# Two relus of image 1 on VectorE, narrow tables behind the third shift, mixer copies at the end of layer 3

## The edit

Image 1's relus of layers 2 and 3 (`a2[:, 1]`, `x4[:, 1]`) go from ScalarE to VectorE, the first as two instructions. The narrow tables (four small sets of matmuls for the mixer) go from ahead of the fold to behind the third shift and into bank 7. VectorE's mixer copies go from ahead of layer 3 to behind its own maps. One `keep_warm` matmul goes ahead of the third shift and one ahead of `q1`; the bias rows of both images now come together, in banks 2 and 7. The two semaphores of the position table's expansion become one.

```diff
@@ -301,7 +301,7 @@
 
         def mixed(b):
 
-            return PB[:, 4 * b + 3, 0:2 * (C2 + C4)].rearrange("p (h n) -> p h n", h=2)
+            return PB[:, 2 + 5 * b, 0:2 * (C2 + C4)].rearrange("p (h n) -> p h n", h=2)
 
         def spread_at(k):
 
@@ -414,7 +414,7 @@
             pool.tensor_copy(inside(xp, 0), rows(x_raw[:, 0])).then_inc(pad_pool, 1)
             pool.wait_ge(pad_pool, 2)
             pool.wait_ge(gate_dve, 1)
-            expand(pool.tensor_copy, SPANS_ACT, WS).then_inc(spans_pool, 1)
+            expand(pool.tensor_copy, SPANS_ACT, WS).then_inc(spans_ready, 1)
             for t in (vbd, hid, a1x, t2p):
                 pool.memset(t[:], 0.0).then_inc(zeroed, 1)
             pool.wait_ge(mask_in, 16)
@@ -456,7 +456,8 @@
                 pool.tensor_copy(shift2[:, :, P1 * g:P1 * g + P1], raw2[0:KX * P1, P1:P1 + KX * P1].rearrange("p (t o) -> p t o", t=KX)).then_inc(wide_pool, 1)
             pool.tensor_scalar(q_bias, col("bq"), float(C) ** -0.5, None, ALU.mult).then_inc(ffw_pool, 1)
             half = W // 2
-            pool.wait_ge(x4_act, B)
+            pool.wait_ge(x4_act, 1)
+            pool.wait_ge(x4_dve, 1)
             pool.tensor_tensor(point(0, 1, half), columns(1, 0, half - 1), columns(1, 1, half), ALU.subtract).then_inc(wv_pool, 1)
             pool.tensor_scalar(point(0, 0, 1), columns(1, 0, 1), -1.0, None, ALU.mult).then_inc(wv_pool, 1)
             pool.tensor_tensor(point(3, 0, half - 1), columns(0, 1, half), columns(0, 0, half - 1), ALU.subtract).then_inc(wv_pool, 1)
@@ -495,7 +496,7 @@
                                    ident[lo:lo + WT, lo:lo + WT].rearrange("k (x y) -> k y x", x=WS)[:, ::-1, ::-1], ACT.Copy, scale=16.0).then_inc(keys_act, 1)
 
             act.wait_ge(gate_dve, 1)
-            expand(act.copy, 0, SPANS_ACT).then_inc(spans_act, 1)
+            expand(act.copy, 0, SPANS_ACT).then_inc(spans_ready, 1)
             act.preload_act_table_set("sigmoid_and_others")
             act.wait_ge(tab_pe, 1)
             act.activation(ptab[:, :], PB[0:WS * SIDE, 3, 0:NH * WS], ACT.Sigmoid).then_inc(tab_act, 1)
@@ -671,18 +672,16 @@
             act.wait_ge(t2_dve, 1)
             second_units(1, slice(None))
             second_units(None, slice(None))
-            for b in range(B):
-                act.wait_ge(fold2_pe, b + 1)
-                act.activation(a2[:, b], PB[0:P1, 5 + b, 0:PX], ACT.Relu, bias=bn(bn_bias, 1, 0, P1), scale=bn(bn_nscale, 1, 0, P1)).then_inc(a2_act, 1)
+            act.wait_ge(fold2_pe, 1)
+            act.activation(a2[:, 0], PB[0:P1, 5, 0:PX], ACT.Relu, bias=bn(bn_bias, 1, 0, P1), scale=bn(bn_nscale, 1, 0, P1)).then_inc(a2_act, 1)
             act.wait_ge(c3_pe, 1)
             act.copy(t3[:, 0:PX], PB[:, 0, 0:PX]).then_inc(t3_act, 1)
             act.wait_ge(halves_dve, 3)
             act.wait_ge(t3_dve, 1)
             for _, o, i in layer_units(3, SCALAR):
                 distance(PB[:, 0:B, 0:PX], n3a[:, o:o + 1], i)
-            for b in range(B):
-                act.wait_ge(sum3_dve, b + 1)
-                act.activation(x4[:, b], sum3[:, b], ACT.Relu, bias=bn(bn_bias, 2)).then_inc(x4_act, 1)
+            act.wait_ge(sum3_dve, 1)
+            act.activation(x4[:, 0], sum3[:, 0], ACT.Relu, bias=bn(bn_bias, 2)).then_inc(x4_act, 1)
 
 
             act.wait_ge(mix_dve, 4)
@@ -821,10 +820,13 @@
                 dve.tensor_tensor(half_w2[:, :].rearrange("p (g s) -> p g s", g=GR), half8.rearrange("p (g s) -> p g s", g=GR),
                                   w2_sum[:, :].unsqueeze(1).to_broadcast([C, GR, OS]), ALU.mult).then_inc(halves_dve, 1)
 
-            def halves_third():
+            def third_inputs():
 
                 own.mark(dve.tensor_scalar(n3a[:, :], w3a, -0.5, None, ALU.mult))
-                own.link(dve.tensor_reduce(shift3_sum[:, :], raw2[0:P1, P1 + KX * P1:RAWW], AX.X, ALU.add))
+                own.mark(dve.tensor_reduce(shift3_sum[:, :], raw2[0:P1, P1 + KX * P1:RAWW], AX.X, ALU.add))
+                dve.wait_ge(fold2_pe, 2)
+                own.link(dve.tensor_scalar(a2[:, 1], PB[0:P1, 6, 0:PX], bn(bn_nscale, 1, 0, P1), bn(bn_bias, 1, 0, P1), ALU.mult, ALU.add))
+                dve.tensor_scalar(a2[:, 1], a2[:, 1], 0.0, None, ALU.max).then_inc(a2_dve, 1)
                 own.link(dve.tensor_scalar(half_t3[:, :], half32[0:P1], shift3_sum[:, :], None, ALU.mult))
                 dve.tensor_tensor(half_w3[:, :], half32, w3a, ALU.mult).then_inc(halves_dve, 1)
 
@@ -929,9 +931,9 @@
                 dve.wait_ge(narrow_in, 16)
                 dve.tensor_copy(mix[:, 0:C2], p1).then_inc(mix_dve, 1)
                 dve.wait_ge(fold_pe, 1)
-                dve.tensor_tensor(mix[:, C2:C2 + C4], q2[:, 0:C4], PB[:, 3, 0:C4], ALU.mult).then_inc(mix_dve, 1)
-                dve.tensor_copy(mix_row[:, C2:C2 + C4], PB[0:1, 3, C4:2 * C4]).then_inc(mix_dve, 1)
-                dve.tensor_copy(twice[:, :], PB[:, 3, 2 * C4:2 * C4 + 3]).then_inc(mix_dve, 1)
+                dve.tensor_tensor(mix[:, C2:C2 + C4], q2[:, 0:C4], PB[:, 7, 0:C4], ALU.mult).then_inc(mix_dve, 1)
+                dve.tensor_copy(mix_row[:, C2:C2 + C4], PB[0:1, 7, C4:2 * C4]).then_inc(mix_dve, 1)
+                dve.tensor_copy(twice[:, :], PB[:, 7, 2 * C4:2 * C4 + 3]).then_inc(mix_dve, 1)
 
             def distance(src, w, i):
                 if i >= DVE_SLOTS:
@@ -989,21 +991,24 @@
             summed(dve, 2)
             for b in range(B):
                 dve.tensor_copy(parts[:, b], PB[:, 4, PX * b:PX * b + PX]).then_inc(parts_dve, 1)
-            halves_third()
-            mixer()
+            third_inputs()
             dve.wait_ge(c3_pe, 2)
             dve.tensor_copy(t3[:, PX:2 * PX], PB[:, 1, 0:PX]).then_inc(t3_dve, 1)
             dve.wait_ge(t3_dve, 1)
             dve.wait_ge(t3_act, 1)
             for _, o, i in layer_units(3, VECTOR):
                 distance(t3[:, :], w3a[:, o:o + 1], i)
+            mixer()
             summed(dve, 3)
             for b in range(B):
                 dve.scalar_tensor_tensor(sum3[:, b], PB[:, 3, PX * b:PX * b + PX], bn(bn_nscale, 2), x3[:, b], ALU.mult, ALU.add).then_inc(sum3_dve, 1)
+            dve.wait_ge(sum3_dve, B)
+            dve.tensor_scalar(x4[:, 1], sum3[:, 1], bn(bn_bias, 2), 0.0, ALU.add, ALU.max).then_inc(x4_dve, 1)
 
 
             dve.wait_ge(zeroed, 14)
-            dve.wait_ge(x4_act, B)
+            dve.wait_ge(x4_dve, 1)
+            dve.wait_ge(x4_act, 1)
             dve.tensor_tensor(point(1), columns(1), columns(0), ALU.add).then_inc(wv_dve, 1)
             dve.tensor_tensor(point(2), columns(1), columns(0), ALU.subtract).then_inc(wv_dve, 1)
             for b in range(B):
@@ -1142,9 +1147,7 @@
             local(range(0, 4))
             for x in range(WS):
                 if x == 0:
-                    pe.wait_ge(spans_act, 1)
-                if x == SPANS_ACT:
-                    pe.wait_ge(spans_pool, 1)
+                    pe.wait_ge(spans_ready, 2)
                 ins = mm(PB[0:WS * SIDE, 3, 0:NH * WS].rearrange("p (s g h x) -> p x g s h", s=2, g=RG // 2, x=WS)[:, x], spans[:, x].rearrange("p k r -> p (k r)"), cw2,
                          start=True, stop=True, skip_group_check=True)
             ins.then_inc(tab_pe, 1)
@@ -1389,24 +1392,22 @@
             pe.wait_ge(t2_dve, 1)
             second_sums(1, range(TAPS))
             gather(2)
-            mm(PB[:, 3, 0:C4], bn(bn_scale, 4, 0, C4).to_broadcast([C4, C]), ident[0:C4, 0:C4], start=True, stop=True, tile_position=(0, 0))
-            mm(PB[0:P1, 3, C4:2 * C4], bn(bn_bias, 4, 0, C4).to_broadcast([C4, P1]), ident[0:C4, 0:C4], start=True, stop=True, tile_position=(0, 0), skip_group_check=True)
-            for b in range(B):
-                to = PB[C2 * b:C2 * b + C2, 3, 2 * C4:2 * C4 + 3]
+            for b in range(B):
+                pe.wait_ge(parts_dve, 1 + b + 1)
+                mm(PB[0:P1, 5 + b, 0:PX], fold[:, 0:P1], parts[:, b], start=True, stop=True).then_inc(fold2_pe, 1)
+            keep_warm(2, 1)
+
+            for b in range(B):
+                pe.wait_ge(a2_dve if b else a2_act, 1)
+                mm(PB[:, b, 0:PX], shift3, a2[:, b], start=True, stop=True).then_inc(c3_pe, 1)
+            mm(PB[:, 7, 0:C4], bn(bn_scale, 4, 0, C4).to_broadcast([C4, C]), ident[0:C4, 0:C4], start=True, stop=True, tile_position=(0, 0))
+            mm(PB[0:P1, 7, C4:2 * C4], bn(bn_bias, 4, 0, C4).to_broadcast([C4, P1]), ident[0:C4, 0:C4], start=True, stop=True, tile_position=(0, 0), skip_group_check=True)
+            for b in range(B):
+                to = PB[C2 * b:C2 * b + C2, 7, 2 * C4:2 * C4 + 3]
                 mm(to[:, 0:2], ident[0:C2, 0:C2], small[0:C2, 15:22:6], start=True, stop=True, tile_position=(0, C2 * b), skip_group_check=True)
                 ins = mm(to[:, 2:3], ident[0:C2, 0:C2], col("p1b", 0, C2), start=True, stop=True, tile_position=(0, C2 * b), skip_group_check=True)
             ins.then_inc(fold_pe, 1)
-            for b in range(B):
-                pe.wait_ge(parts_dve, 1 + b + 1)
```

(31 more changed lines are left out.)

## The program it belongs to

```python
def adder_conv(x, w, ...):            # out = -sum |patch - w|
    return -jnp.sum(jnp.abs(pf - wr), axis=-1)      # for every output channel wr
# block 2, P = 32 channels inside
h = relu(bn1(adder_conv(shift_conv(x, w1s), w1a)))              # layer 1: 128 -> 32
h = relu(bn2(adder_conv(shift_conv(h, w2s, pad=1), w2a, pad=1)))# layer 2: 32 -> 32, 3x3
x = relu(bn3(adder_conv(shift_conv(h, w3s), w3a)) + x)          # layer 3: 32 -> 128
# block 3
q = relu(bn(q1 @ x)); q2 = relu(bn(q2 @ q)); ...                # 128 -> 64 -> 32 channels
# then attention in channel space, a 3x3 fusion convolution, relu
```

## Baseline

| | before |
|---|---|
| time, median of 3 runs | 160.19 us |
| the profiled execution: its time, its span | 161.01 us, 158.6 us |
| spans of the cores | 157.8 to 158.7 us |
| granted TensorE clock | 0.998 to 1.000 |
| busy: TensorE, VectorE, ScalarE, GpSimd | 95%, 79%, 62%, 15% |
| narrow tables on TensorE | 96.80 to 97.64 us |
| last sum of layer 3 ends, `sum3` starts | 132.06, 132.14 us |
| `gate` expanded for the position table: ScalarE, GpSimd end | 8.36, 8.15 us |

### Profiler output for the unedited kernel

One profiled execution on the slowest core, in us unless ns is written; L12 is line 12 of the kernel. 1 busy time (PEld: TensorE's weight loads), 2 busy tenths in 40 slices (PEclk: granted clock), 3 DMA queues, 4 the chain that ended last, 5 costly groups with the idle time before them and its releaser, 6 DMA issues.

```text
span 158.6 us, 3467 instructions; the slowest of 8 cores (157.8 to 158.7 us)
## 1 busy us (share of the span) xinstructions
PE 150.6 (95%) x1371; PEld 95.6 (60%) x1371; DVE 125.7 (79%) x327; ACT 97.6 (62%) x223; POOL 24.6 (15%) x49
## 2 busy tenths in 40 slices
PE   6899699899999999999999999999999999999993
PEld 2577466366797888655664544345555455658771
DVE  1995568999698999938998995799999995425782
ACT  3987368653134332648698972799999992422270
POOL 6485150740000004000000000000000003520000
PEclk9999999999999999999999999999999999999999
DMA  5921499000000000000000000000000000000001
GB/s 116 218 56 45 125 241 303 26 4 0 4 0 0 4 0 0 0 0 4 0 2 4 0 0 0 4 2 0 0 4 0 2 0 4 0 2 0 0 0 66
DMA packets 2407, 4.90 MB, mean 31 GB/s; under 512 B 469, under 2 KB 1367, under 8 KB 2391
## 3 DMA queue, kind: packets, MB, share of 16 engines
q1 hardware_dynamic: 2113, 4.42, 10.5%
q10 hardware_dynamic: 278, 0.27, 0.6%
HBM read 4.36 MB, written 0.32 MB: 30 GB/s over the span
## 4 chain that ended last, share of the span: by engine, by line
PE 77%; DVE 9%; DMA 6%; ACT 4%; issue 1%
PE PB L1301 19%; PE PB L1291 15%; PE PB L1267 10%; PE PB L1428 4%; DMA postab<-ptab 2%; DVE prob L858 2%; DMA pos_rows<-postab 2%; PE PB L1279 2%; DMA early_pack<-in_early 2%; PE PB L1333 2%; PE PB L1131 2%; PE PB L1489 2%; PE PB L1261 1%; ACT prob L541 1%; PE PB L1069 1%
## 5 line engine op out<-in xcount | busy, mean ns | idle before, releaser
L942 DVE TENSOR_SCALAR prob<-t,adder_pack 128x512 f32<-128x512 f32 (+1 forms) x86 | 33.0, 463 | 0.1
L634 ACT ACTIVATE products<-PB,n3a 128x512 f32<-128x512 f32 x52 | 30.2, 882 | 0.6 <-DVE t L995 0.6
L1301 PE MATMUL PB<-prob,adder_pack 128*32 128x512 f32 x152 | 29.8, 596 | 0.0
L1301 PE MATMUL PB<-products,adder_pack 128*32 128x512 f32 x104 | 29.8, 601 | 0.0
L1291 PE MATMUL PB<-prob,adder_pack 128*32 128x256 f32 (+1 forms) x134 | 21.8, 491 | 0.0
L942 DVE TENSOR_SCALAR prob<-t2p,adder_pack 128x512 f32<-128x512 f32 (+1 forms) x57 | 19.8, 422 | 0.8 <-PE PB L1291 0.7
L1291 PE MATMUL PB<-products,adder_pack 128*32 128x256 f32 (+1 forms) x80 | 20.0, 489 | 0.0
L634 ACT ACTIVATE products<-t2p,n2a 128x512 f32<-128x512 f32 (+1 forms) x34 | 18.4, 625 | 2.4 <-DVE t2p L985 1.4
L1267 PE MATMUL PB<-x2p,ffw 128*128 128x256 f32 x72 | 17.4, 382 | 0.0
L1301 PEld LDWEIGHTS PB<-prob,adder_pack 128*32 128x32 f32 x152 | 12.8, 108 | 5.9 <-issue 2.1
L1267 PEld LDWEIGHTS PB<-x2p,ffw 128*128 128x128 f32 x72 | 13.1, 189 | 1.7
(11 more groups left out here) (284 smaller groups left out, 263.9 us busy)
## 6 DMA issues: line engine op xcount, KB each, us to landing
ffw<-in_dw SPq DMA_DIRECT2D x2, 576.0 KB, 7.4
late_pack<-in_late SPq DMA_DIRECT2D x1, 864.0 KB, 8.2
adder_pack<-in_adder SPq DMA_DIRECT2D x1, 407.5 KB, 7.5
attn_pack<-in_attn SPq DMA_DIRECT2D x1, 386.0 KB, 5.6
ffn_pack<-in_ffn SPq DMA_DIRECT2D x1, 320.0 KB, 4.2
depth_pack<-in_depth SPq DMA_DIRECT2D x1, 274.0 KB, 6.2
x_raw<-in_x SPq DMA_DIRECT2D x2, 128.0 KB, 2.7
pos_rows<-postab SPq DMA_DIRECT2D x1, 256.0 KB, 3.5
```

The costliest lines, as they stand in the source:

```text
L634: act.activation(slot[:, 0:PX] if len(src.shape) == 2 else slot, src, ACT.Abs, bias=bias, scale=0.5).then_inc(unit_act, 1)
L942: dve.tensor_scalar(slot[:, 0:PX] if len(src.shape) == 2 and src.shape[-1] == PX else slot, src, w, None, ALU.max).then_inc(unit_dve, 1)
L1301: ins = mm(PB[P1 * j:P1 * j + P1, 3], sel32[:, P1 - 1 - u % P1:2 * P1 - 1 - u % P1], slot, start=False, stop=False, tile_position=(0, P1 * ...
```

## A guess before measuring

VectorE and ScalarE, making layer 3's distance maps, were taken to set that layer's end, and TensorE to be the chain behind it. Terms of 0.45 + 0.3 = 0.75 us off 160.19 us gave 159.4 us, range 159.0 to 159.95.

## Timing with the edit

The kernel now needs 1.6% more time.

The changed kernel takes 162.72 us (median of 4 executions, 162.29 to 163.11) against 160.19 us before; the ratio is 1.0165 with a 95% interval of 1.0131 to 1.0199. It is slower by 2.5 us, where 159.4 us (159.0 to 159.95) was forecast.

What follows compares the result with a forecast made beforehand.

Steps and rivals of the forecast that it cites:

- its sums of layer 3 start about 0.25 us later: Layer 3's start on TensorE: 0.46 us lost waiting for `parts`, 0.27 us saved by one dummy matmul fewer.
- its spare 2 us: TensorE in layer 3: the 2 us to spare in 29.74 us should absorb its start about 0.25 us later.
- The way to the other side: Layer 3: TensorE paces it, slots fill and stall the makers, VectorE's two instructions are slower; 160.6 us; slower given 0.06.
- The makers of maps set the end of layer 3: Layer 3: VectorE and ScalarE, making 128 distance maps, hardly idle; their start, 0.4 to 0.55 us earlier, sets its end.
- 0.6 us had been put down: Ahead of layer 3: VectorE's relu of image 1, two instructions, estimated at 0.6 us together, ending near 99.0.
- Behind layer 3 the chain gets 0.3 us shorter: Behind layer 3, TensorE is the gapless chain; the 0.32 us dummy ahead of the mixer's first product goes, counted as 0.3.
- The mixer copies fit into VectorE's idle time at the layer's end: End of layer 3: the mixer copies move into VectorE's idle 1.25 us there.
- The sum, 0.75 us: Whole kernel: 0.45 us plus 0.3 us off 160.19 us, giving 159.4 us.
- its larger term: Layer 3: 0.45 us of the 0.75 us sum, from the makers of maps starting 0.4 to 0.55 us earlier.

## Afterwards

### Why the prediction was wrong

The main cause of the outcome is TensorE's granted clock. In the changed kernel it fell to half for about 3.5 or 7 us (twice the missing 1.1% or 2.1% of 160 us) at the start of layer 3 on 10 of 24 cores, in every execution, and a core so hit is 1.9 or 3.5 us longer, while a core at full clock gained. The fall comes from the place of the narrow tables, tiny matmuls of 0.65 us between the third shift and the layer's first sums. With only the tables put back ahead of the fold the kernel took 159.75 us (1 core of 88 with a lower clock). The kernel before with only the tables and the mixer copies moved took 161.76 us (16 of 72), against 160.3 us (3 of 200) for the kernel before beside it. On another chip than these two, for which no run of the changed kernel is on record, it took 159.95 us with the tables among the layer's sums (0 of 80) and 160.01 us with them left in place and two dummy matmuls behind them (0 of 80).

Point by point:

- *TensorE loses 0.46 us waiting for the copy of layer 2's sums and saves a dummy of 0.27 us, so its sums of layer 3 start about 0.25 us later (the two terms give 0.19), which its spare 2 us absorb.* This is the step that failed. It priced TensorE's stretch between the layers in time alone, at full clock. The arithmetic was close (the sums start 0.41 us later on a core at full clock, 5.93 us instead of 5.52 us behind the end of layer 2's sums, and it is nearly absorbed: VectorE's 76 maps took 30.36 us instead of 30.18), but the same edit cost TensorE half its speed for microseconds on some core. The forecast had no term for the clock, though it saw that a dummy went and that fold, shift and tables would now follow each other. The way to the other side that it named was slots that fill because TensorE starts late; slots did fill, VectorE waiting 2.9 us on a low core, but because of the clock.
- *The makers of maps set the end of layer 3, and would start 0.4 to 0.55 us earlier.* They started 0.23 us earlier (3.68 instead of 3.91 us behind the end of layer 2's sums). The fold did start about 0.35 us earlier, as said. But the relu of image 1 took VectorE 0.53 and 0.28 us, 0.85 us from start to end, where 0.6 us had been put down, and the second shift had to wait for it. VectorE then lost 0.18 us of that in its maps, and layer 3 ended 0.06 us earlier instead of 0.45 us: this term was mis-sized by almost all of it.
- *Behind layer 3 the chain gets 0.3 us shorter, as a dummy goes.* It got 0.48 us shorter: from the end of layer 3 to the mixer's first product it is 1.60 us instead of 2.08 us, 0.32 us for the dummy and 0.16 us because the bias rows of both images now follow each other in one piece (1.06 us instead of twice 0.61 us).
- *The mixer copies fit into VectorE's idle time at the layer's end.* They did; `sum3` still waited 0.85 us for TensorE behind them.
- *The sum, 0.75 us.* At full clock it was 0.54 us from the end of layer 2 on, and about 0.7 us over the mean span of a core, so the total came near while its larger term was nearly nothing: that is luck. The kernel with only the tables put back ahead of the fold shows what the rest of the change is worth: 0.4%, with a ratio of 0.9956 (0.9935 to 0.9977).

That the gap ahead of the fold was the trigger was the first theory after the result, and it fell: with the gap filled by two dummies the kernel still took 162.18 us, with a lower clock on 8 cores of 24. The missing dummy had a share: with it put back the kernel took 161.17 us, with 20 low cores of 80, only one of them for the longer time (5 of 10 in the changed kernel).

The Trainium skill, page "TensorE: Matmul & The Clock Gate", section "Why this matters for your kernels", puts drops of the clock in mid-kernel down to idle gaps between bursts of matmuls. Here the longest gap of TensorE in the 50 us before the fall was 0.52 us, and closing it did not help; so in this kernel the measurement decides for the place of the tables and not for the gap.

That the place of the tables decides is shown. Why it does is not. The thin work forms one piece in either order, as tables, fold and shift also follow each other when the tables stand first, and the length of that piece doesn't sort the kernels: from the end of layer 2's sums to the layer's first plain product (`half_w3`) it is 3.45 us with the tables ahead of the fold (1 low core of 88) and, with the gap filled, 3.85 us, of which the first 0.54 us are the two dummies (8 of 24). What does sort them is the time from the end of the fold to that product: about 1.6 us in the kernel before, with the tables ahead, and with them among the sums, where the clock holds, and 2.2 to 2.3 us in the four kernels where it falls; with two dummies behind the tables it is 2.7 us, 0.54 us of it dummies, and the clock holds. That is a reading, as no run moved the fold or the shift. Open too is why the kernel before showed 3 low cores of 200.

### What to carry to other kernels

Small matmuls (few columns, few rows of the array) are not free filler for TensorE between two dense stretches. Here 0.65 us of them did no harm right behind the sums of one layer and, moved between the last shift and the sums of the next, made a kernel of 160.3 us take 161.76 us, so try such work in more than one place. Look at spans and clock core by core before anything else: when some cores of a run are faster than before and others slower by a fixed step, the change is two effects, and a metric that takes the slowest of 8 cores shows the worse one nearly every time. A dummy matmul is worth what its place makes of it: with 0.54 us of them behind the tables the kernel took 160.01 us instead of 162.72 us, though not in runs side by side, and with the same ahead of the fold 162.18 us, which doesn't stand clear of the spread.

### What the runs showed of the hardware

- The clock fell although TensorE had not been idle for more than 0.52 us at a time in the 50 us before, near 101 us, behind the tables, and it stayed at half through over 5 us of back-to-back matmuls on core 0: 10 to 16 matmuls in each 2 us instead of 24.
- It comes in steps: low cores show a mean clock of 0.989 or 0.979, hence spans of about 159.1 or 160.7 us against 157.2 us.
- Which cores fall changes from execution to execution, and how many do goes with the program: 10 of 24 in the changed kernel, 20 of 80 with the dummy put back, 1 of 88 with the tables ahead of the fold. The Trainium skill's page "TensorE: Matmul & The Clock Gate", Part 1, section "What's actually happening", says that the monitor's timing isn't reset when a kernel starts, so that the point of a change varies from run to run; the changing cores, and falls that begin at 101.2 to 101.8 us on the four low cores of one execution, are in keeping with that.
- On 32 partitions and 256 columns, VectorE's first instruction of the relu (scale and bias, read from PSUM) took 0.53 us and its second (maximum with 0, read from SBUF) 0.28 us, while ScalarE did both in one instruction of 0.56 us. Whether the memory or the operands make the difference isn't shown.
